# A causal mask added by trimmed 32-row products, fillers in the first modulation, and new orders on four engines

### Which function is being tuned?

```python
mod = (_silu(L0_c) @ L0_wmod).reshape(L0_c.shape[0], 6, 1, -1)
sa, ca, ga, sb, cb, gb = (mod[:, 0], mod[:, 1], mod[:, 2], mod[:, 3], mod[:, 4], mod[:, 5])
# ga, gb: sign kept, magnitude at least 0.25
h = _layernorm(x, axis=-1) * (1 + ca) + sa
x = x + ga * attention(h, w_attn, b_attn, w_proj, b_proj)   # att = where(tril, q @ k.T * scale, -inf); softmax; @ v
h = _layernorm(x, axis=-1) * (1 + cb) + sb
gate, up = split(h @ ternary_quant(w_gate_up).T)            # per group of 64: sign(w) * mean|w|, or 0
x = x + gb * (rms_norm(silu(gate) * up) @ ternary_quant(w_proj).T)
```

### What does the change do?

The masks in `consts` are replaced by `unit` (a shifted identity of 32 rows, repeated for each row group) and two tables, `above` and `below`. For each 32 rows i of a block, each of the four row groups multiplies its 32 rows of `unit` with the table and adds to the columns where the mask can be non-zero, in both diagonal blocks at once: 16 products with 256, 192, 128 and 64 columns in place of 4 with 256. Two fillers of 512 columns stand between the column groups of the first modulation, six in all. In the new orders of the engines' streams, all `heads_out` are done by ScalarE, the split of `weighed_out`, `weights_out`, `values_out`, `modulated1`, `shift_out`, `y_out`, `hidden_low` and `squares` between the engines is another, and PSUM banks are given out anew. In the start, `project_qk(0, 1)` and `turn_x(1)` come ahead of the first scores and `project_v(0)` behind them; `scores_by_key` of batch 0 begins ahead of the last two `scores_by_query` of batch 1, and `project_out(0)` and the first `turn_weights` come ahead of most of `scores_by_key` of batch 1. The diff, cut to its core (the reordered calls are shown for the start alone, on ScalarE and TensorE):

```diff
-        maskq = consts[:, P:3 * P]
-        maskk = consts[:, 3 * P:5 * P]
-        select = consts[:, 5 * P:5 * P + NQUAD * P].rearrange("p (u n) -> p u n", u=NQUAD)
+        unit = consts[:, P:3 * P - ROWS]
+        above = consts[:, 3 * P - ROWS:4 * P - ROWS]
+        below = consts[:, 4 * P - ROWS:5 * P - ROWS]
+        select = consts[:, 5 * P - ROWS:].rearrange("p (u n) -> p u n", u=NQUAD)
...
             normalized1(0).then_inc(normalized1_done, 1)
+            act.wait_ge(turn_x_done, 1)
+            modulated1(0, 0).then_inc(modulated1_act, 1)
+            act.wait_ge(inverse_deviation1_done, 2)
+            normalized1(1).then_inc(normalized1_done, 1)
             act.wait_ge(project_qk_done, 1)
             act.wait_ge(bqk_in, 16)
-            heads_out(0, 0, 0).then_inc(heads_out_act, 1)
-            act.wait_ge(inverse_deviation1_done, 2)
-            normalized1(1).then_inc(normalized1_done, 1)
-            act.wait_ge(project_v_done, 1)
-            act.wait_ge(fill_ready, 6)
-            values_out(0, 1).then_inc(values_out_act, 1)
...
+            def one_row(rows, i):
+
+                return unit[rows, P - ROWS * (i + 1):2 * P - ROWS * (i + 1)]
+
+            def diagonals(blocks):
+
+                return blocks.rearrange("p (a n) -> p a n", n=P)
 
             def modulation(n, at):
 
@@ -1296,6 +1306,8 @@
                         for k in range(CT):
                             first = (3 * n + j) * C + t * P
                             last = mm(o, wmod_sb[:, k, first:first + P], csT[:, k, :], start=(k == 0), stop=(k == CT - 1))
+                        if n == 0 and (j, t) != (1, CT - 1):
+                            keep_warm(2, NBANKS - 1)
                 return last
 
             def gate_rows(at):
@@ -1354,8 +1366,12 @@
                 for g in range(4):
                     rows = slice(ROWS * g, ROWS * (g + 1))
                     mm(to[g][:, T:HW], q_sb[b % 2][rows, t, 0:P], k_sb[b % 2][rows, t, e, 0:P], start=False, stop=False)
-                for g in range(4):
-                    last = mm(to[g][:, P:HW], ident16, maskq, start=False, stop=True)
+                for i in range(4):
+                    n = P - ROWS * i
+                    for g in range(4):
+                        rows = slice(ROWS * g, ROWS * (g + 1))
+                        last = mm(diagonals(to[g][:, P:HW])[:, :, P - n:P], one_row(rows, i), above[rows, 0:n].unsqueeze(1)
+                                  .to_broadcast([ROWS, 2, n]), start=False, stop=(i == 3))
...
                 if b not in SELECTED:
-                    for g in range(4):
-                        last = mm(to[g][:, 0:T], ident16, maskk, start=False, stop=True)
+                    for i in range(3, -1, -1):
+                        n = ROWS * (i + 1)
+                        for g in range(4):
+                            rows = slice(ROWS * g, ROWS * (g + 1))
+                            last = mm(diagonals(to[g][:, 0:T])[:, :, 0:n], one_row(rows, i), below[rows, P - n:P].unsqueeze(1)
+                                      .to_broadcast([ROWS, 2, n]), start=False, stop=(i == 0))
...
             turn_x(0, 0).then_inc(turn_x_done, 1)
-            pe.wait_ge(modulated1_dve, 1)
+            pe.wait_ge(modulated1_act, 1)
             keep_warm(3, 0)
             pe.wait_ge(wqk_in, 16)
             project_qk(0, 0, 0).then_inc(project_qk_done, 1)
+            project_qk(0, 1, 1).then_inc(project_qk_done, 1)
+            pe.wait_ge(normalized1_done, 2)
+            turn_x(1, 2).then_inc(turn_x_done, 1)
+            pe.wait_ge(heads_out_done, 1)
+            pe.wait_ge(const_in_, 16)
+            scores_by_query(0, 0, 4, 6).then_inc(scores_by_query_done, 1)
             pe.wait_ge(wv_in, 16)
-            project_v(0, 1).then_inc(project_v_done, 1)
-            pe.wait_ge(heads_out_act, 1)
-            pe.wait_ge(const_in_, 16)
-            scores_by_query(0, 0, 2, 4).then_inc(scores_by_query_done, 1)
-            pe.wait_ge(values_out_act, 1)
-            scores_by_query(0, 1, 0, 6).then_inc(scores_by_query_done, 1)
-            pe.wait_ge(normalized1_done, 2)
+            project_v(0, 0).then_inc(project_v_done, 1)
+            pe.wait_ge(modulated1_dve, 1)
             pe.wait_ge(maxima_done, 1)
-            turn_x(1, 2).then_inc(turn_x_done, 1)
-            project_qk(0, 1, 3).then_inc(project_qk_done, 1)
+            scores_by_query(0, 1, 2, 4).then_inc(scores_by_query_done, 1)
...
-    masked = np.where(np.arange(P)[None, :] > np.arange(P)[:, None], np.float32(MASKED), np.float32(0.0))
+    row, col = np.arange(P)[:, None] % ROWS, np.arange(2 * P - ROWS)[None, :]
+    unit = (col == P - ROWS + row).astype(np.float32)
+    above = np.where(col[:, :P] > row, np.float32(MASKED), np.float32(0.0))
+    below = np.where(col[:, :P] < P - ROWS + row, np.float32(MASKED), np.float32(0.0))
     select = np.zeros((P, NQUAD, P), np.float32)
     for u in range(NQUAD):
         for g in range(4):
             for part in range(2):
                 select[ROWS * g + part * H + 4 * u + g, u, :] = 1.0
-    consts = np.concatenate([ident, masked, masked, masked.T, masked.T, select.reshape(P, -1)], 1).astype(bf16)
+    consts = np.concatenate([ident, unit, above, below, select.reshape(P, -1)], 1).astype(bf16)
```

More of the change, by code:

```diff
@@ L597, in _ @@
+            act.wait_ge(project_qk_done, 3)
+            heads_out(1, 0, 1).then_inc(heads_out_done, 1)
+            act.wait_ge(project_qk_done, 4)
+            heads_out(1, 1, 0).then_inc(heads_out_done, 1)
             act.wait_ge(wraw_in[1], 16)
             weights_bf16(1).then_inc(weights_bf16_done, 1)
+            act.wait_ge(gate_rows_done, 1)
+            gate_rows_out(1).then_inc(gate_rows_out_done, 1)
+            act.wait_ge(weights_bf16_done, 2)
+            weight_signs(1).then_inc(weight_signs_done, 1)
@@ L638, in _ @@
+            weighed_out(0, 1, 2).then_inc(weighed_out_act, 1)
             act.wait_ge(turn_y_done, 1)
             y_out(0, 0).then_inc(y_out_act, 1)
+            act.wait_ge(turn_max_done, 2)
+            shift_out(1, 1).then_inc(shift_out_act, 1)
+            act.wait_ge(scores_by_key_done, 5)
+            exps(1, 0, 0, 4).then_inc(exps_done, 1)
+            exps(1, 0, 1, 6).then_inc(exps_done, 1)
+            act.wait_ge(turn_weights_done, 2)
+            weights_out(1, 2).then_inc(weights_out_act, 1)
@@ L997, in _ @@
             maxima(0, 2, 0, 2).then_inc(maxima_done, 1)
-            maxima(0, 2, 1, 6).then_inc(maxima_done, 1)
-            dve.wait_ge(modulation_done, 2)
-            columns_out(1, 0).then_inc(columns_out_done, 1)
             dve.wait_ge(group_scale_done, 1)
             above_half(0).then_inc(above_half_done, 1)
+            dve.wait_ge(weights_bf16_done, 2)
+            magnitudes(1).then_inc(magnitudes_done, 1)
+            maxima(0, 2, 1, 4).then_inc(maxima_done, 1)
+            dve.wait_ge(scores_by_query_done, 4)
+            maxima(0, 3, 0, 2).then_inc(maxima_done, 1)
+            maxima(0, 3, 1, 6).then_inc(maxima_done, 1)
+            dve.wait_ge(modulation_done, 2)
+            columns_out(1, 1).then_inc(columns_out_done, 1)
+            dve.wait_ge(maxima_done, 8)
+            split_maxima(0).then_inc(split_maxima_done, 1)
+            dve.wait_ge(scores_by_query_done, 5)
+            maxima(1, 0, 0, 2).then_inc(maxima_done, 1)
+            maxima(1, 0, 1, 4).then_inc(maxima_done, 1)
             dve.wait_ge(value_bias_done, 1)
@@ L1093, in _ @@
+            dve.wait_ge(turn_weights_done, 8)
+            weights_out(7, 4).then_inc(weights_out_dve, 1)
+            dve.wait_ge(scores_by_query_done, 10)
+            maxima(2, 1, 0, 0).then_inc(maxima_done, 1)
+            maxima(2, 1, 1, 6).then_inc(maxima_done, 1)
             dve.wait_ge(above_half_done, 3)
@@ L1095, in _ @@
             scaled(nc.vector, 2).then_inc(scaled_done, 1)
-            dve.wait_ge(residual_done, 2)
-            moments2(1).then_inc(moments2_done, 1)
-            dve.wait_ge(scores_by_query_done, 9)
-            maxima(2, 0, 0, 0).then_inc(maxima_done, 1)
-            maxima(2, 0, 1, 6).then_inc(maxima_done, 1)
+            dve.wait_ge(turn_heads_done, 3)
+            divided(1, 0, 4).then_inc(divided_done, 1)
+            dve.wait_ge(turn_heads_done, 4)
+            divided(1, 1, 5).then_inc(divided_done, 1)
+            dve.wait_ge(scores_by_query_done, 11)
+            maxima(2, 2, 0, 0).then_inc(maxima_done, 1)
             dve.wait_ge(scaled_done, 3)
@@ L1103, in _ @@
             signed(2).then_inc(signed_done, 1)
+            maxima(2, 2, 1, 2).then_inc(maxima_done, 1)
             dve.wait_ge(signed_done, 3)
@@ L1117, in _ @@
+            dve.wait_ge(scores_by_query_done, 12)
+            maxima(2, 3, 0, 2).then_inc(maxima_done, 1)
+            dve.wait_ge(turn_weights_done, 12)
+            weights_out(11, 0).then_inc(weights_out_dve, 1)
+            maxima(2, 3, 1, 4).then_inc(maxima_done, 1)
+            dve.wait_ge(hidden_high_done, 1)
```

(142 more changed lines are left out.)

975 lines of the change are left out of this document (411 added, 564 removed).

### What did one profiled run look like?

How to read it: one execution, slowest core, us unless ns; L and a number is a source line. 1 busy time by engine, 2 the same in 40 slices (tenths; PEclk the granted TensorE clock), 3 DMA queues, 4 the chain that set the end, 5 groups by cost and what they waited for, 6 DMA issues and landing times.

```text
span 170.5 us, 4097 instructions
## 1 busy us (share of the span) xinstructions
PE 160.5 (94%) x1739; PEld 133.0 (78%) x1739; DVE 126.1 (74%) x219; ACT 104.4 (61%) x159; POOL 81.5 (48%) x88
## 2 busy tenths in 40 slices
PE   7979999988998897999999999999999999999991
PEld 2647898566666675889988989788786899998991
DVE  2180799989999997899959889755474677685553
ACT  3204999997776844995789112679574263884800
POOL 5236000097039989705347755655335202576911
PEclk9957999999999999999999999999999999999997
DMA  5999930000510000000000000000001001000011
GB/s 137 382 349 385 381 117 0 2 4 0 206 48 4 0 4 0 4 0 0 0 4 2 0 4 0 0 4 0 4 4 63 4 0 62 0 4 0 0 62 62
DMA packets 7113, 9.80 MB, mean 57 GB/s; under 512 B 820, under 2 KB 5812, under 8 KB 6968
## 3 DMA queue, kind: packets, MB, share of 16 engines
q1 hardware_dynamic: 6392, 9.18, 15.5%
q10 hardware_dynamic: 704, 0.37, 0.7%
HBM read 8.50 MB, written 1.06 MB: 56 GB/s over the span
## 4 chain that ended last, share of the span: by engine, by line
PE 80%; DVE 14%; issue 3%; ACT 1%; DVEq 0%; ACTq 0%
PE PS L1428 16%; PE PS L1335 9%; PE PS L1437 6%; PE PS L1398 5%; PE PS L1353 5%; PE PS L1418 5%; PE PS L1343 4%; PE PS L1358 4%; DVE nparts L878 4%; PE PS L1289 4%; PE PS L1319 4%; PE PS L1376 4%; PE PS L1298 2%; DVE wmask L238 2%; PE PS L1447 2%
## 5 line engine op out<-in xcount | busy, mean ns | idle before, releaser
L1428 PE MATMUL PS<-h2p,wguT 128*128 128x256 f32 x256 | 33.6, 287 | 0.3 <-DVE hb L920 0.3
L878 DVE TENSOR_REDUCE nparts<-PS 128x6 f32<-128x768 f32 x32 | 28.6, 950 | 6.9 <-PE PS L1358 6.9
L1428 PEld LDWEIGHTS PS<-h2p,wguT 128*128 128x128 f32 x256 | 31.5, 191 | 0.6 <-DVE hb L920 0.5
L518 ACT ACTIVATE probs<-PS 128x768 f32<-128x768 f32 x32 | 24.0, 810 | 7.1 <-PE PS L1385 4.4
L301 POOL TENSOR_SCALAR_AFFINE_SELECT probs<-probs 128x1024 f32<-128x1024 f32 x12 | 14.7, 1229 | 10.4 <-ACT probs L518 10.4
L534 ACT ACTIVATE sg<-PS 128x512 f32<-128x512 f32 x16 | 9.4, 593 | 15.7 <-PE PS L1428 15.6
L322 POOL TENSOR_TENSOR hsq<-hsq 128x512 f32<-128x512 f32 x11 | 15.1, 1377 | 7.4 <-ACT hsq L544 6.9
L1335 PE MATMUL PS<-hT,wqk 128*128 128x256 f32 x64 | 16.8, 413 | 0.0
L920 DVE TENSOR_TENSOR hb<-sg,PS 128x512 f32<-128x512 f32 x16 | 10.8, 685 | 7.6 <-ACT sg L534 7.4
L279 POOL TENSOR_TENSOR rstd<-vareps,expo 128x2 f32<-128x2 f32 x8 | 5.6, 704 | 20.1 <-DVE nmean L825 19.8
L1335 PEld LDWEIGHTS PS<-hT,wqk 128*128 128x128 f32 x64 | 13.0, 208 | 2.2 <-issue 0.3
(11 more groups left out here) (123 smaller groups left out, 336.9 us busy)
## 6 DMA issues: line engine op xcount, KB each, us to landing
wraw<-in_w_gate_up SPq DMA_DIRECT2D x2, 1024.0 KB, 10.1
xs<-in_x SPq DMA_DIRECT2D x4, 256.0 KB, 6.3
wmod_sb<-in_wmod SPq DMA_DIRECT2D x1, 1024.0 KB, 11.1
wraw<-in_w_down SPq DMA_DIRECT2D x1, 1024.0 KB, 13.1
gate<-gates SPq DMA_DIRECT2D x1, 1024.0 KB, 6.0
out_x<-ob SPq DMA_DIRECT2D x8, 128.0 KB, 1.8
wmod_sb<-in_wmod SPq DMA_DIRECT2D x1, 512.0 KB, 4.4
wqk<-in_w_attn SPq DMA_DIRECT2D x1, 512.0 KB, 5.3
```

The source lines that it names most:

```text
L518: return nc.scalar.activation(probs[:, u, 2 * h:2 * h + 2, :], two_banks(at)[:, :, 0:HW], ACT.Exp, scale=SCALE)
L878: return nc.vector.tensor_reduce(nparts[b % 2][:, u, 2 * h:2 * h + 2, :], two_banks(at)[:, :, 0:HW].rearrange("p a (k n) -> p a k n", n=P) ...
L1428: last = mm(bank(at + g)[:, i * T:(i + 1) * T], wguT[:, n % CT, col:col + P], h2p[:, n // CT, n % CT, :], start=(n == 0), stop=(n == 2 * C ...
```

### How long did it take before?

| | |
|---|---|
| median of 3 runs | 173.36 us (173.24 to 174.03) |
| profiled execution | 172.18 us, span 170.5 us |
| granted clock, mean | 0.975 of full speed |
| TensorE (PE) busy | 160.5 us, 94% |
| VectorE (DVE) busy | 126.1 us, 74% |
| ScalarE (ACT) busy | 104.4 us, 61% |
| GpSimd (POOL) busy | 81.5 us, 48% |
| chain that ended last | PE 80%, DVE 14%, issue 3%, ACT 1% |

### What happened to the run time?

Change in run time: +1.5%.

| | before | after |
|---|---|---|
| median of 20 runs, us | 172.13 (169.28 to 174.03) | 173.04 (172.13 to 174.63) |
| profiled execution, us | 172.18, span 170.5 | 173.01, span 171.0 |
| granted clock, mean | 0.975 | 0.995 |
| TensorE busy, us | 160.5 | 156.2 |
| VectorE busy, us | 126.1 | 127.5 |

The kernel is slower by a ratio of 1.0153 (95% interval 1.0108 to 1.0198). Ratios leave out disturbed runs, here all of the kernel before, so that this one is larger than that of the two medians, 1.005.

The account below looks back on a forecast made before the run. TensorE was taken to bound most of the span, VectorE the stretch from 50 to 60 us. Mask (2.4 and 0.5 us), fillers (1.5 us) and orders (nothing) were summed to about 4.2 us, giving 169.2 us, range 166.0 to 172.3 us.

Parts of the forecast that it names:

- I expect nothing from the new orders, give or take 1.5 us: Reordered streams of all engines: claimed to neither gain nor lose time, within 1.5 us either way.
- The mask, put at 2.9 us: Masks of all 20 calls: sixteen 32-row products replace four full-array ones, saving 2.4 us in eight calls, 0.5 us in twelve.
- the 0.3 us forecast: Mask of one call: sixteen short products, row groups side by side, take about 0.3 us against 0.54 us.
- the 0.3 us saved a call: Mask of each call: shorter products plus nearly 0.1 us from not leaving the 32-row layout save some 0.3 us.
- the eight calls: Mask calls of batches 2 and 3, where TensorE is full: claimed to save 2.4 us.
- the twelve others: Remaining mask calls, largely behind VectorE: claimed to save about 0.5 us.
- The fillers, put at 1.5 us net: First modulation: six fillers costing about 1.3 us hold the clock from 8 to 16 us, leaving 1.5 us gained.
- A saving on TensorE hardly counts where VectorE is full: From 50 to 60 us VectorE is busy 9.93 of 10 us, so a TensorE saving there hardly counts.
- The strongest way to the slower side: Short mask products cost 0.8 us a call, adding 2.1 us; clock falls, fillers add 1.3 us: 176.8 us; slower had 0.07.

### Why was the prediction wrong?

The forecast was 169.2 us, with 166.0 to 172.3 us as the range, and 0.86 for faster. The kernel took 173.04 us where the one before took 172.13 us, and the ratio was 1.0153 (1.0108 to 1.0198). The forecast took 4.2 us off the 173.36 us of the first three runs, while the median of 20 runs is 172.13 us; this start, 1.2 us too high, hides a part of the miss: 4.2 us were to be gained and 0.9 us were lost. **The main cause is the new orders of the engines' streams: with the trimmed mask and the six fillers, but the orders of before, the kernel took 170.40 us (173.04 us for the kernel before beside it), 2.6 us less than the 173.04 us with all of the change.** Against the kernel before, the ratio is 0.9868 (0.9820 to 0.9915) with the old orders and 1.0153 with the new. With the old mask and the six fillers, both timed in one comparison, the new orders cost 3.6 us, 175.69 us against 172.05 us. The side is sure; the size is 2.1 us by the spans of the traces, 2.6 us by the medians, and more by the ratios.

- **"I expect nothing from the new orders, give or take 1.5 us": this step failed, and it turned the sign.** TensorE's idle time from 30 to 70 us is 8.1 us after, 5.6 us with mask and fillers in the old orders, 3.4 us before. (The eight fillers that came with the new orders, 1.7 us, are on top; part of it is saved elsewhere, as the span is only 2.1 us longer.) In the new orders VectorE does weight work ahead of batch 1's last maxima, which end at 50.3 us and not at 41.3 us, and that batch's `scores_by_key` begin at 55.4 us and not at 50.2 us (behind `project_out` of batch 0, which comes 4.9 us earlier); from there TensorE waits by turns for ScalarE's exponentials and modulation. From 70 us on TensorE is as full in the new orders as in the old, so that the time is lost before. The change of the orders was there to be read, and it was not followed through.
- **What single step of the orders costs the time stays open.** Moving the maxima ahead of two weight steps started `scores_by_key` 1.4 us earlier and made the kernel 7.4 us slower (180.41 us), since TensorE then waited 5.1 us for the second third of the weights and worked at a granted clock of 0.50 for 5 us behind the wait. Moving the last third of the weights behind the second as well gave 179.52 us, with a wait of 3.8 us for the last third; moving that third alone gave 181.62 us, as VectorE stood idle 4.75 us. In both the clock was about 0.50 for 3 to 6 us behind the wait. Taking out the eight fillers that the new orders add in the middle gave 172.69 us, 0.35 us less, which is not clear of the differences between comparisons. VectorE is so full up to about 90 us that each repair made a worse wait elsewhere. A late maximum is what the trace shows of the loss; that it is the whole of it is argued, not shown.
- **The mask, put at 2.9 us: the mechanism was right and the size was not; this term failed too.** The row groups do work side by side: sixteen products took 0.28 us, close to the 0.3 us forecast. But the 0.54 us of the old mask, and the 0.3 us saved a call, were read from a call with 32-row products behind it. Those 0.54 us hold 0.17 us for the change of layout; with a full-array product behind it the old mask took 0.37 us. Ahead of 32-row products 0.37 us can be saved (0.87 to 0.50 us), ahead of a full-array one 0.09 us (0.70 to 0.61 us), as the change of layout only moves to the other end of the mask. Of the eight calls that were to bring 2.4 us six are of the second kind, and the two others saved 0.08 and 0.06 us, as the scores behind them waited for VectorE's `hidden`. From `project_out` of batch 1 to that of batch 2 the eight calls brought 60.34 us down to 59.70 us, 0.64 us instead of 2.4 us; the twelve others brought that first `project_out` 0.22 us earlier (68.73 to 68.51 us) instead of 0.5 us. Traces of the old orders give 0.8 us in all (169.7 to 168.9 us span), and the runs at a mean clock of 1.00 give 0.6 us (170.7 to 170.9 us down to 170.1 to 170.2 us). The medians give 1.65 us (172.05 to 170.40 us), with more low-clock runs on the side of the old mask.
- **The fillers, put at 1.5 us net: right up to the first maxima, too high at the end.** With the fillers alone the clock was 1.00 from 8 to 16 us where it had been 0.54 and 0.61, and the first maxima began at 16.77 us and not at 18.32 us, 1.55 us earlier. The end came 0.8 us earlier in the traces (170.5 to 169.7 us span): two pairs of weight steps on VectorE between 46 and 54 us took 2.90 and 3.71 us instead of 2.35 and 3.43 us. By the medians the kernel took 172.05 us against 173.04 us, 1.0 us less. In runs where the clock held anyway (0.997 or more) there was nothing to gain: 170.1 and 170.8 us without them, 170.7 to 171.8 us with them.
- **Two sums of the forecast do not come out.** The terms 2.4, 0.5 and 1.5 us add up to 4.4 us and not to 4.2 us. Six fillers of 512 columns at 0.54 us for 1,024 columns are 1.6 us and not 1.3 us; the traces show 0.43 us for two (8.00 to 8.43 us in the kernel after), so that the 1.3 us was right and its source not. Neither changes the side.
- **"A saving on TensorE hardly counts where VectorE is full": right.** With the shorter mask in the old orders TensorE's idle time from 30 to 70 us rose from 4.2 to 5.6 us, and the work behind it began only 0.22 us earlier. VectorE's maxima of batch 1 had begun only 0.22 us earlier too (34.55 to 34.33 us).
- **The strongest way to the slower side named the wrong reason.** It had the short products cost 0.8 us a call and the clock fall in spite of the fillers. The sixteen products took 0.28 us, and the clock was 1.00 from 8 to 16 us in the profiled execution. That the orders could be the reason was not among the rivals.

The sum of the parts, by medians: 173.04 us before in that comparison, less 1.0 us for the fillers, less 1.65 us for the mask, gives 170.4 us; the kernel with the new orders too, timed in another comparison, took 173.04 us, which leaves 2.6 us for the orders. By the spans of the traces the same steps are 170.5, 169.7, 168.9 and 171.0 us.

### What carries over to other kernels?

A diff that moves calls on four engines is a change of its own, often the largest one: follow for each moved call what its result frees and who waits for it, where one engine is full, before giving it a zero. The price of a product on TensorE depends on its neighbours: measure a saving from the start of the product ahead to the start of the one behind, at the very place where it is to count, as layout changes at its ends can move rather than vanish. A wait on TensorE can cost more than its length: here the clock was at about 0.50 for 3 to 6 us behind waits of 3.8 and 5.1 us. Where two engines are both nearly full, trying one move at a time says which wait comes next, and not where the time was lost; putting back all the orders at once gave the answer.

### What did the hardware show that was not expected?

- A change between 32-row and full-array products cost 0.11 us on leaving the 32-row layout and 0.17 us on entering it: the same eight instructions took 0.22 us up to a 32-row product and 0.33 us up to a full-array one, and the same four full-array products took 0.37 us up to a full-array product and 0.54 us up to a 32-row one. Sixteen 32-row products with 256 to 64 columns took 0.28 us, 17.5 ns each.
- VectorE's steps were longer at times when GpSimd was at work: the addition of 2048 columns took 2.12 us at 68.02 us, beside GpSimd's masking from 66.92 to 69.06 us, and 1.22 us at 54.85 us, where GpSimd was idle. The pair of steps that took 0.55 us longer with the fillers alone ran from 46.56 to 49.46 us, beside GpSimd's work from 47.40 us on; in the kernel before GpSimd began only at 49.39 us, near the pair's end. What in GpSimd's work does it was not tried.
- Behind TensorE's wait of 5.1 us the granted clock was 0.50 from 76 to 81 us, though TensorE was busy 4.95 of these 5 us.
- The same fillers did not always hold the clock: with six in the first modulation it was 1.00 from 8 to 16 us in seven traces, and 0.89 and 0.68 in the one without the middle fillers, where TensorE's work up to then was the same.
